# A gated recurrence kernel: the gated state in two pieces, x differences moved on GpSimd, one low part moved ahead of the scans

## The diff under test

The order changes on POOL and DVE; ACT copies the gated state in two pieces, and PE waits for each piece where it first needs it. No arithmetic changes: the gating, the copy and the low part work on chunks 0 and 1 as one instruction and on chunk 2 as another, in sequences 2 to 14. Nothing is loaded or stored in another place of the program.

The new waits and the code that moves (the rest of the diff only counts the semaphores anew, since sequences from 2 on raise `y_ready`, `y_hi` and `y_lo` twice):

```diff
+        def y_before(n):
+            return n if n <= 2 else 2 * n - 2
+        def y_groups(n):
+            return ((0, KH),) if n < 2 else ((0, 2), (2, KH))
...
                 pool.wait_ge(in_x[p], 8 * (n - p) + 16)
                 pool.wait_ge(x_split, n)
-                pool.wait_ge(xt_ready, n - 1)
+                if n > DIRECT:
+                    pool.wait_ge(h2_ready, 3 * (n - 3) + 1)
                 x = x_raw[:, p]
                 pool.tensor_tensor(v[:, 1], delays(x, 3), delays(x, 1), ALU.subtract).then_inc(x_diff, 1)
                 pool.tensor_tensor(v[:, 2], delays(x, 4), delays(x, 2), ALU.subtract).then_inc(x_diff, 1)
                 pool.tensor_tensor(v[:, 0], delays(x, 2), delays(x, 0), ALU.subtract).then_inc(x_diff, 1)
+
+            def x_differences_late(n, p):
+
+                x = x_raw[:, p]
                 pool.tensor_tensor(v[:, 3], delays(x, 2), delays(x, 1), ALU.subtract).then_inc(x_diff, 1)
                 pool.tensor_tensor(v[:, 4], delays(x, 3), delays(x, 2), ALU.subtract).then_inc(x_diff, 1)
...
                     rsqrt(n, 1)
                     pool.wait_ge(xn2_ready, 3 * n + NT)
+                    if n + 3 < NSEQ:
+                        x_differences_late(n + 3, 1 - p)
...
+                if at(i, 1):
+                    x_differences(3, 1)
+                    x_differences_late(3, 1)
                 if not at(i, 0) and exists(i + 2):
-                    x_differences(i + 2, p)
                     terms_low(i + 2)
+                if not at(i, 0) and exists(i + 3):
+                    x_differences(i + 3, 1 - p)
                 if not at(i, 0):
                     residual(i, p)
...
             def y_part(n):
-                act.wait_ge(y_ready, n + 1)
-                need(act, att_done, 3 * n)
-                act.activation(y_by_tile(gated_parts(n)[0]), state_by_tile(), ACT.Copy).then_inc(y_hi, 1)
+                for k, (a, b) in enumerate(y_groups(n)):
+                    act.wait_ge(y_ready, y_before(n) + k + 1)
+                    if k == 0:
+                        need(act, att_done, 3 * n)
+                    act.activation(y_by_tile(gated_parts(n)[0], a, b), state_by_tile(a, b), ACT.Copy).then_inc(y_hi, 1)
...
-            def gated(n, p):
-                dve.wait_ge(scanned, 3 * n + 3)
-                dve.wait_ge(gate_ready, 3 * n + 3)
-                dve.tensor_tensor(state[:, :, :], state[:, :, :], gate[:, p], ALU.mult).then_inc(y_ready, 1)
+            def gated(n, p, k=0):
+                a, b = y_groups(n)[k]
+                dve.wait_ge(scanned, 3 * n + b)
+                if k == 0:
+                    dve.wait_ge(gate_ready, 3 * n + 3)
+                dve.tensor_tensor(state[:, a:b], state[:, a:b], gate[:, p, a:b], ALU.mult).then_inc(y_ready, 1)
...
-                recur(i, range(0, 1))
-                xa_low(i + 1, BANK_T1)
-                recur(i, range(1, KH))
-                gated(i, p)
-                if exists(i + 2):
-                    x_combine(i + 2, p)
-                y_low(i)
+                if at(i, 1):
+                    recur(i, range(0, 1))
+                    xa_low(i + 1, BANK_T1)
+                    recur(i, range(1, KH))
+                    gated(i, p)
+                    x_combine(3, 1)
+                    y_low(i)
+                else:
+                    xa_low(i + 1, BANK_T1)
+                    recur(i, range(0, 2))
+                    gated(i, p, 0)
+                    recur(i, range(2, KH))
+                    gated(i, p, 1)
+                    y_low(i, 0)
+                    y_low(i, 1)
+                    if exists(i + 2):
+                        x_combine(i + 2, p)
                 ffn_low(i - 1, 0)
...
-                        if t == 0 and (k == 0 or at(n, NSEQ - 1)):
-                            pe.wait_ge(y_lo, n + 1 + k)
+                        if t == 0 and at(n, NSEQ - 1):
+                            pe.wait_ge(y_lo, y_before(n) + 1 + k)
+                        elif t == 0 and k in [a for a, b in y_groups(n)]:
+                            pe.wait_ge(y_lo, y_before(n) + 1 + (k > 0))
```

More of the change, by code:

```diff
@@ L279, in y_tile, with state_by_tile, y_by_tile @@
             return y[:, (t * KH + k) * TT:(t * KH + k + 1) * TT]
-        def state_by_tile():
-            return state[:, :, :].rearrange("p a b -> p (a b)").rearrange("p (m s r) -> p s m r", s=NT, r=NR)
-        def y_by_tile(y):
-            return y.rearrange("p (s m r) -> p s m r", s=NT, r=NR)
+        def state_by_tile(a, b):
+            flat = state[:, :, :].rearrange("p a b -> p (a b)")
+            return flat.rearrange("p (m s r) -> p s m r", s=NT, r=NR)[:, :, a * NQ:b * NQ]
+        def y_by_tile(y, a, b):
+            return y.rearrange("p (s m r) -> p s m r", s=NT, r=NR)[:, :, a * NQ:b * NQ]
         def state_chunk_by_tile(c):
@@ L573, in gate_gelu @@
                 act.wait_ge(gi_done, 6 * n + 2 * KH)
-                need(act, y_ready, n - 1)
+                need(act, y_ready, y_before(n - 1))
                 for c in chunks:
@@ L592, in gates_tanh @@
                     if m == KH:
-                        need(act, y_lo, n)
+                        need(act, y_lo, y_before(n))
                     dst = decay[:, n % 2, m] if m < KH else state[:, m - KH]
@@ L649, in y_part_chunk @@
             def y_part_chunk(n, c):
-                act.wait_ge(y_ready, n + 1 + c)
+                act.wait_ge(y_ready, y_before(n) + 1 + c)
                 if c == 0:
@@ L975, in recur, with y_low @@
                                            ALU.add).then_inc(scanned, 1)
-            def gated(n, p):
-                dve.wait_ge(scanned, 3 * n + 3)
-                dve.wait_ge(gate_ready, 3 * n + 3)
-                dve.tensor_tensor(state[:, :, :], state[:, :, :], gate[:, p], ALU.mult).then_inc(y_ready, 1)
-            def y_low(n):
-                dve.wait_ge(y_hi, n + 1)
+            def gated(n, p, k=0):
[4 more added lines that the diff above has]
+                dve.tensor_tensor(state[:, a:b], state[:, a:b], gate[:, p, a:b], ALU.mult).then_inc(y_ready, 1)
+            def y_low(n, k=0):
+                a, b = y_groups(n)[k]
+                dve.wait_ge(y_hi, y_before(n) + k + 1)
                 yh, yl = gated_parts(n)
-                dve.tensor_tensor(y_by_tile(yl), state_by_tile(), y_by_tile(raw(yh)), ALU.subtract).then_inc(y_lo, 1)
+                dve.tensor_tensor(y_by_tile(yl, a, b), state_by_tile(a, b), y_by_tile(raw(yh), a, b),
+                                  ALU.subtract).then_inc(y_lo, 1)
             def ffn_low(n, half):
@@ L1084, in low_chunk @@
                 def low_chunk(c):
-                    dve.wait_ge(y_hi, n + 1 + c)
+                    dve.wait_ge(y_hi, y_before(n) + 1 + c)
                     dve.tensor_tensor(y_chunk_by_tile(flat_ul, c), state_chunk_by_tile(c),
```

## What the kernel has to compute

```python
h = tok(x)                # frames t, t+3, t+6 side by side, times W, plus b: 369 frames of 256
z = layernorm(h)
gate, u = split(z @ Wi.T)               # 384 features each
u = causal_depthwise_conv(u, 4 taps) + conv_b
forget, inp = split(u @ Wg.T + bg)
alpha = exp(-8 * softplus(base) * sigmoid(forget))
beta = sqrt(1 - alpha**2 + 1e-6)
state[t] = alpha[t] * state[t-1] + beta[t] * sigmoid(inp[t]) * u[t]      # a scan over 369 frames
h = h + (gelu(gate) * state) @ Wo.T
h = h + ffn(layernorm(h))               # 256 -> 1024, gelu, -> 256, weights replaced by alpha * sign
```

## Where the time went without the edit

| | before |
|---|---|
| median of 3 runs | 631.71 us (630.98 to 632.09) |
| the profiled execution | 631.12 us, span 629.3 us |
| busy, share of the span | PE 93%, DVE 85%, ACT 70%, POOL 39% |
| mean granted PE clock | 0.986 of full speed |

### One profiled run, no edit

One profiled execution on the slowest core, in us unless ns is written; L12 is line 12 of the kernel. 1 busy time (PEld: TensorE's weight loads), 2 busy tenths in 40 slices (PEclk: granted clock), 3 DMA queues, 4 the chain that ended last, 5 costly groups with the idle time before them and its releaser, 6 DMA issues.

```text
span 629.3 us, 10539 instructions
## 1 busy us (share of the span) xinstructions
PE 586.5 (93%) x3976; PEld 572.9 (91%) x3976; DVE 537.3 (85%) x1184; ACT 440.8 (70%) x646; POOL 244.9 (39%) x213
## 2 busy tenths in 40 slices
PE   8999699899999999999999999999999999999885
PEld 8899599899899998989899898989989898999885
DVE  5875879998998989898898989889998988988774
ACT  5687776767858595875859587685858678584852
POOL 4413422543354254345435334444523544410240
PEclk9998989899999999999999999999999999999998
DMA  8300000101001010100001010100101000000001
GB/s 322 128 1 26 0 1 1 49 1 38 13 3 47 1 50 2 43 8 19 30 2 50 1 48 2 29 23 1 50 0 49 2 13 14 1 25 1 26 1 48
DMA packets 5918, 18.38 MB, mean 29 GB/s; under 512 B 582, under 2 KB 951, under 8 KB 5484
## 3 DMA queue, kind: packets, MB, share of 16 engines
q1 hardware_dynamic: 5580, 17.43, 8.4%
q10 hardware_dynamic: 288, 0.28, 0.3%
HBM read 11.67 MB, written 6.05 MB: 28 GB/s over the span
## 4 chain that ended last, share of the span: by engine, by line
PE 33%; DVE 18%; issue 17%; ACT 16%; POOL 14%; DMA 1%; POOLq 0%; SPq 0%; DVEq 0%; ACTq 0%
PE ps L1185 33%; ACT decay L611 4%; POOL v L386 3%; DVE state L967 3%; ACT state L595 3%; DVE state L954 3%; POOL v L382 2%; POOL v L384 2%; DVE u_l L985 2%; POOL v L385 2%; ACT beta L626 2%; ACT L725 2%; ACT xb_h L604 1%; POOL v L383 1%; DVE v L852 1%
## 5 line engine op out<-in xcount | busy, mean ns | idle before, releaser
L1185 PE MATMUL ps<-u_h,wg_h 128*128 128x370 f32 x288 | 98.0, 340 | 1.1 <-DVE u_l L949 1.1
L405 POOL TENSOR_TENSOR rstd<-var_eps,mhalf 123x3 f32<-123x3 f32 (+2 forms) x46 | 35.9, 781 | 158.4 <-DVE var_eps L900 158.4
L1185 PE MATMUL ps<-u_l,wg_h 128*128 128x370 f32 x288 | 96.2, 334 | 0.0
L1185 PE MATMUL ps<-u_h,wg_l 128*128 128x370 f32 x288 | 95.9, 333 | 0.0
L1185 PE MATMUL ps<-xb_h,w_sign 128*128 128x370 f32 x256 | 87.8, 343 | 2.3 <-DVE xb_l L960 2.2
L1185 PE MATMUL ps<-w_sign,g_l 128*123 128x256 f32 x384 | 89.3, 281 | 0.0
L1185 PE MATMUL ps<-w_sign,g_h 128*123 128x256 f32 x384 | 89.1, 281 | 0.0
L1185 PE MATMUL ps<-xb_l,w_sign 128*128 128x370 f32 x256 | 86.1, 336 | 0.0
L391 POOL TENSOR_TENSOR v_l<-v,v_h 128x1230 fp32r<-128x1230 f32 x13 | 45.0, 3463 | 95.9 <-ACT v_h L526 95.9
L929 DVE SCALAR_TENSOR_TENSOR uc<-ps,par,uc 128x368 f32<-128x368 f32 (+2 forms) x144 | 77.0, 593 | 2.0 <-ACT uc L568 1.6
L637 ACT ACTIVATE g<-ps,par,alpha 128x369 f32<-128x369 f32 x128 | 75.3, 696 | 2.3 <-PE ps L1185 2.1
(11 more groups left out here) (174 smaller groups left out, 1695.7 us busy)
## 6 DMA issues: line engine op xcount, KB each, us to landing
x_raw<-xT SPq DMA_DIRECT2D x16, 375.0 KB, 8.9
out<-sums SPq DMA_DIRECT2D x15, 369.0 KB
g<-wgT SPq DMA_DIRECT2D x1, 1152.0 KB, 10.7
sums<-w1T SPq DMA_DIRECT2D x1, 1024.0 KB, 6.2
g<-w2T SPq DMA_DIRECT2D x1, 1024.0 KB, 4.9
sums<-wtokT SPq DMA_DIRECT2D x2, 384.0 KB, 6.4
uc<-wiT SPq DMA_DIRECT2D x1, 768.0 KB, 8.5
beta<-woT SPq DMA_DIRECT2D x1, 384.0 KB, 7.8
```

The lines of the kernel that those rows point to most:

```text
L405: pool.tensor_tensor(rstd[which][0:TT, tiles], var_eps[which][0:TT, tiles], mhalf[0:TT, tiles], ALU.pow).then_inc(rstd_ready[which], 1)
L1185: ins = pe.matmul(acc, a, b, start=(first and k == 0), stop=(last and k == len(pairs) - 1))
```

## Timing with the edit

Change in run time: -3.3%.

| | before | changed |
|---|---|---|
| median of 4 runs | 631.75 us (630.98 to 632.09) | 610.37 us (609.64 to 611.74) |
| ratio, 95% interval | | 0.9666 (0.9644 to 0.9687) |
| the profiled execution | 631.12 us, span 629.3 us | 611.0 us, span 609.1 us |
| from one D to the next, steady part | 36.39 us | 34.54 us |

A forecast was written before the change was run, and what follows sets the result against it. PE, waiting at D for a DVE and ACT chain, gave a 36.39 us period; DVE's loop of 34.8 would bound next. Twelve periods save 19.1, +0.9 ahead, -0.7 at the end: -18.9, median 612.8 us, range 607.5 to 619.5.

The forecast's parts named there:

- the sum's own case: Whole kernel: the summed terms come true, giving 610.5 to 615 us, with a chance of 0.45.
- D and B: PE's waits ahead of D (1.51 us) and B (0.31 us) go; D keeps a cover of 1.4 us.
- Beside the scans: DVE's scans and gating without POOL's differences beside them: 0.72 + 0.24 = 0.96 us of DVE time back.
- The held adds: Tiny DVE adds of `moments` that meet POOL's moved differences or `finish`: held 0.30 and 0.58 us.
- Rival 1: DVE's tiny adds begin only when POOL has ended: saving 16.1 us, time 616, up to 619; chance 0.2.
- The rest of DVE's loop: DVE from `add_att` to the next input term: 15.25 us becomes 15.16, with 0.88 more work and 0.97 of wait gone.
- The bound: Steady part: DVE's loop of 34.76 us becomes the bound, 0.2 over PE's floor of 34.57; PE waits at E.
- rival 2: DVE's meetings with POOL don't happen or fall into idle time; PE's floor holds: 609.2 us, perhaps 608; chance 0.2.
- Ahead of the steady part: Before sequence 2's input term, which has no wait for ACT, the two held `moments` delay in full: +0.9 us.
- The tail: Last bodies: no differences left, so the gaps of the last D and B go: -0.7 us.
- 3: PE's wait only moves from D to another place: period falls about 0.7 us, 8 us in all, 623; chance 0.07.
- 4: Slower: POOL's differences cost 1.2 us each in their new place, DVE's loop 37.5 us, time 645; chance 0.05.

The follow-up runs named there:

- first experiment: Changed kernel with all five POOL differences back beside the scans, the split and the new DVE order kept; 624.27 us, ratio 0.9888 to the kernel before.
- second experiment: Changed kernel with the gated state in one piece again (gating, copy, low part as single instructions); 651.24 us, ratio 1.0315 to the kernel before.

## Afterwards

### Why the prediction held, and where it was off

The saving in the profiled execution is 20.1 us, 18.9 were predicted. The median lies 2.4 below the predicted 612.8: 1.2 of it is this, and 1.2 is chance, as the profiled execution was 0.6 under its median before and is 0.6 over it now. 610.37 is in the range, but 0.1 under the sum's own case of 610.5 to 615. Step by step:

- **D and B.** Right: both waits are gone. Both low parts are there at 303.39 + 1.43 = 304.82 and D starts at 305.95, so of the cover of 1.4 us at least 1.1 was there.
- **Beside the scans.** 1.73 for the pair and 0.93 + 0.54 for the gating, as taken. What the stretch would cost with the differences in it was not part of the sum; it is 5.52 instead of 4.02 (first experiment), more than the 0.96 that I read off the kernel before: the first pair of scans and the first gating cost 0.82 more, the last scan and the second gating 0.67.
- **The leg to `ffn_low`.** 10.29 measured, 10.45 predicted: 0.16 too much.
- **From `ffn_low` to `add_att`.** 9.16, predicted 9.15.
- **The held adds.** Both at the predicted instructions. The rule of the sum (POOL's end less the add's own start less 0.14) gives 317.92 - 317.38 - 0.14 = 0.40 and 325.76 - 324.98 - 0.14 = 0.64; the adds took 0.56 and 0.80 in place of 0.17, so 0.39 and 0.63. Its inputs were off: predicted were 0.30 and 0.58. POOL's first difference starts 0.59 behind `add_att`, not 0.5; the three together took 2.06, as predicted (2.04). The second add comes 0.21 earlier than I had it against POOL, since a wait of DVE ahead of it is gone (next point), and the two late differences took 0.14 less than 1.30. The prediction also put the held adds at 0.4 to 0.6 in its last paragraph; its own sum gives 0.75 for the second, and it took 0.80. Rival 1 (the adds begin only when POOL has ended) is out: it wants 0.54 and 0.78.
- **The rest of DVE's loop.** 15.10, predicted 15.16. The held adds cost 0.14 more than I had, but a wait I had not credited is gone too. It is in this row of DVE's timeline of the kernel before; in the changed kernel the same instruction (L860, 322.82) has no bracket:

```profile
295.00 0.43 DVE L838 SCALAR_TENSOR_TENSOR h<-ps,h 123x256 f32<-123x256 f32 x1 [0.21 <-PE ps L1185]
```

- **The bound.** Right: DVE is the bound by 0.2 or less, and PE meets it at E (with three matmuls less it waits there and nothing gets faster). The terms are off: DVE's loop 34.55 for 34.76, PE's floor 34.37 for 34.57. PE's floor is lower by the slow starts behind each gap (B 6.08 instead of 6.19, D shorter by 0.1), which rival 2 had named and put at 0.1. Twelve periods gave 21.8 us instead of 19.1; this is the term that was mis-sized most.
- **Ahead of the steady part.** +0.9 predicted, +1.86 measured, the largest miss against me. The two held adds cost 0.41 and 0.62 (rows below) instead of 0.88 together; POOL's five differences of sequence 3 beside the norm, scaling and scan of sequence 1, which I left out, cost 0.24 by the next `xa_low` (they hold DVE for more, but its wait there falls from 3.21 to 1.73); and 0.6 is a wait of DVE for PE at 68.33, in a stretch where PE ran at another clock. The windows of the kernel before, then of the changed one, show it (stretch and its length; busy us of PE, PEld, DVE, ACT and POOL; granted clock, DMA share, GB/s):

```profile
55.00:62.00 7.00, 6.58 (x41) 6.25 (x40) 5.62 (x5) 4.14 (x7) 0.58 (x1) 0.78 0.18 57
62.00:70.00 8.00, 7.18 (x59) 7.00 (x59) 6.58 (x15) 6.46 (x10) 1.79 (x3) 0.98 0.00 0
```

```profile
55.00:62.00 7.00, 5.60 (x42) 5.06 (x41) 5.51 (x6) 4.02 (x7) 0.37 (x1) 1.00 0.19 57
62.00:70.00 8.00, 6.64 (x43) 6.67 (x44) 6.06 (x13) 6.60 (x9) 1.16 (x2) 0.79 0.00 0
```

  About 20% are missing from the mean granted clock in both, but from 62 to 70 instead of from 55 to 62. The input term of sequence 2 stands between 121.58 and 123.43 in the versions run here, and at 123.43 in the changed kernel's second profile, 0.52 later than in its first. So part of this term differs from run to run; how much of the 1.86 belongs to the change stays open. The two held adds of the prologue, on DVE:

```profile
109.99 0.58 DVE L912 TENSOR_TENSOR moment<-stats 123x6 f32<-123x6 f32 x1
...
117.61 0.79 DVE L912 TENSOR_TENSOR moment<-stats 123x4 f32<-123x4 f32 x1
```

- **The tail.** 0.16 gained, 0.7 predicted. The 0.7 came: from the input term of sequence 14 to that of 15 it is 33.83 (537.63 to 571.46) instead of 34.55 (557.59 to 592.14). But the last D ran at the lower of PE's two clocks (1.2 GHz), with a step of 0.21 from matmul to matmul instead of 0.12, and 1.08 were lost there; behind the last add of DVE, up to the end of the last store, it is 0.6 less. The granted clock of this stretch in the changed kernel (columns as above); in the kernel before it was 1.00 from 599.7 to 602.5:

```profile
579.00:582.40 3.40, 3.35 (x15) 3.31 (x16) 1.80 (x3) 3.34 (x7) 0.00 (x0) 0.51 0.00 0
```

  In both kernels PE had waited 2.0 us in two waits just ahead of it, so why the clock fell in one only stays open; the changed kernel's second profile has the 0.51 too.
- **The rivals.** 2: both meetings took place. 3: no feed of PE is late in the steady part but `xb_low`, and that one by the slow starts at E alone. 4: POOL's differences take 0.72 and 0.62 in their new place, not 1.2, and `rsqrt` starts 3.37 after `add_att`, 0.07 over the bound that I gave as a sign of being wrong. That sign did appear; the 0.39 of the held add explains it, which the bound should have allowed for, and it cost nothing beyond it.

So the structure held, and that the total is so near is in part luck, as the errors cancelled: 2.7 us too little gained in the steady part, 1.0 too little lost ahead of it, 0.5 too much gained in the tail. What I had not seen at all is how near a cliff both kernels stand. The order of DVE's second `ffn_low` and POOL's `terms_low` is kept by 0.35 us in the changed kernel, and turned over it costs 2.1 us a period. In the kernel before it was kept by 0.16 (timeline of both engines):

```profile
318.81 0.92 DVE L995 TENSOR_TENSOR g_l<-g,g_h 128x738 fp32r<-128x738 f32 x1
...
318.97 3.46 POOL L391 TENSOR_TENSOR v_l<-v,v_h 128x1230 fp32r<-128x1230 f32 x1 [7.03 <-ACT v_h L526]
```

The prediction moved both and did not weigh it; the second experiment fell over it.

### What to carry to other kernels

Where two engines hold each other, moving an instruction to another moment pays by where the cost lands: the same five differences cost 1.5 us on a leg that all loops share, and 1.0 on a leg of DVE alone that had idle time to give. Before and after such a move, list each pair of DVE and POOL instructions that can meet and note by how much which one starts first; a wait added elsewhere can turn that order round and cost more than what it was to save. When two engines' loops lie within 0.2 us, test each alone by taking a little work off it, and expect at most the distance to the next loop.

### What the runs showed of the hardware

- A DVE instruction with two inputs in SBUF that started while POOL was in such an instruction of its own was held by the overlap less 0.14 us, in each meeting with a single POOL instruction read here: 0.39 and 0.63 for an add of four to six elements (0.17 alone), and 326.43 + 2.83 - 327.01 - 0.14 = 2.11 for one of 738 elements (3.03 instead of 0.92). The Trainium skill, SBUF — State Buffer, section "SBUF: two separate sides", says that whichever of the two starts first gets the shared pair for its whole instruction and the other fully blocks. On who is held the runs agree, 2.14 us a period by the order alone. On how much, they lie 0.14 below a full block each time: the held instruction ends its own duration less 0.14 behind POOL's end.
- A TENSOR_SCALAR of two elements, with no second tensor as input, was held as well: 0.56 instead of 0.17, ending 0.02 behind POOL's end (324.73 + 0.63), when three differences stood behind `finish`.
- The hold goes the other way too, when DVE starts first: `terms_low` takes 2.85 alone and 3.27 when it starts 0.35 behind an `ffn_low` of 0.92, so 0.42 for an overlap of 0.57; a difference takes 0.62 alone and up to 1.39 beside a scan.
- A first matmul of 370 columns behind a short gap took 0.43 or 0.44 us instead of 0.33, at full granted clock, so closing a gap gave about 0.1 more than the gap.
